# Moving the last three value tiles of a batch from the next step's head to the end of their own step, in a cross-attention and FFN kernel

## Chip, cores and metric

The kernel runs on one core of one Trainium2 chip. The metric is the device time of one launch in microseconds (us). Its median over three runs is 850.58 us (850.36 to 851.06).

## What is computed

One layer for 32 batches of 56 query rows (128 wide) and 1500 context rows (128 wide): a residual cross-attention with 16 heads of 8, then a residual feed-forward part with one expert. Cut to what matters here:

```python
k = split_heads(ctx @ Wk + bk); v = split_heads(ctx @ Wv + bv)
q = split_heads(layernorm(x) @ Wq + bq)
attn = softmax(einsum('bhqd,bhkd->bhqk', q, k) / sqrt(8))
x = x + merge_heads(einsum('bhqk,bhkd->bhqd', attn, v)) @ Wo + bo
h = relu(layernorm(x) @ W1[1] + b1[1])      # the gates put all weight on expert 1 in float32
x = x + h @ W2[1] + b2[1]
```

The softmax takes the row maximum off the scores before the exponential, and divides by the row sums at the end.

## The kernel before, in words

**Tiles and steps.** All five engines run hand-written programs that are held together by semaphores. The work goes in steps, one for each batch b, and a step works on three batches at once. For batch b it computes scores, exponentials and values; for b+1 the maxima of the scores (and the values' projection V); for b+2 the context's transposes (T) and the key projection (K). It also finishes batch b-1 (its sums, their inverse, the division). `steps` (line 209) runs step -1 and some first steps unrolled, then a loop with two steps per turn, then the last ones.

The 1500 keys are 12 tiles of 125. A step has four slots (0 to 3) of three key tiles. Each tile has two score units, one for each half of the heads, so a slot has units n = 0 to 5 and a step has 24 of them (numbered 0 to 23 below). A score unit is two matmuls (`score`, L486) into one of two PSUM banks.

**Who does what.** TensorE (PE) runs all matmuls in the order that `step` (line 522) writes out. ScalarE (ACT) takes the exponential of each score unit (`exponent`, L654), copies the V products (`store_v`, L663) and the transposed context (`store_ctx_t`, L669), and stores the high part of K (L677). VectorE (DVE) reduces the 24 maxima of a step (`reduce_max`, L830), splits the shift into three bfloat16 parts (`split_shift`, L836 to L848), copies the sums' accumulator (`store_acc`, L810) and stores the low part of K (L853). GpSimd (POOL) splits the context and packs queries; SyncE (SP) issues the DMAs that pack K.

**Waits that matter here.** All engines take their instructions in order.

- Score unit n (from 2 on) waits until exponential n-2 of its batch is done (line 484), because its PSUM bank is then free.
- `attend` (line 491) multiplies the probabilities of one key tile with the values: 24 matmuls of 32 or 17 columns of weights (L501). It waits for both exponentials of its tile.
- `score_max` (line 455) computes one block of scores for a maximum (L463). From the fourth of a batch on it waits until the maximum three before it is reduced, as there are three banks for them.
- `turn_sums` (L510) and `spread_inverse` (L518) bring the sums of batch b-1 into columns and their inverse into rows.
- `shift_rows` (L471) writes the shift of b+1 into rows 96 to 127 of two banks. It waits for `split_shift`, which waits for all 24 maxima. DVE and ACT each copy a half into `q_pack` (L874, L700), and scores 0 and 1 of the next step wait for these copies.

**The order around the change.** The last slot of step b runs on PE: scores 18 and 19, the sums of b-1 turned, values of tiles 6 to 8, scores 20 and 21, a V product, scores 22 and 23, the spread of the inverse, the shift rows, the last V product (place "late"). Slot 0 of step b+1 then runs scores 0 and 1, the values of tiles 9 to 11 of batch b, a maximum, score 2, a maximum, score 3, a maximum, T of two units, and so on. ACT, in its own order, runs exponentials 22 and 23, its half of the shift copy, the copy of the last V product, then exponential 0 of the next step.

The maxima are dealt out over places in a slot by two tables: `MX_PLACES` (line 84) names nine places, and `MX_COUNTS` (line 85) says for each of the four slots how many maxima stand in each place (6, 7, 7 and 4 before). Place "early" is at n = 4 ahead of the slot's T, K or V product, place 5 between scores 4 and 5. `MX_FIRST` derives from the table, and DVE's order follows it.

Of the kernel before, what the change touches and what calls it, by code (L numbers as in the profile page):

```python
# [42 lines left out]
def xattn_ffn_kernel(nc, x, ctx, Wk, bk, Wv, bv, Wq, bq, Wo, bo, W1, b1, W2, b2, out):  # L43
# [4 lines left out]
    KT = 12  # L48
# [24 lines left out]
    ST = 3  # L73
    SLOTS = KT // ST
    SU = 2 * ST
    LAST = SLOTS - 1
# [5 lines left out]


    MX_PLACES = (1, "sums", "attend", 2, 3, "early", 4, 5, "late")
    MX_COUNTS = ((0, 0, 0, 1, 1, 1, 1, 1, 1), (1, 0, 1, 1, 1, 0, 1, 1, 1), (1, 0, 1, 1, 1, 1, 1, 1, 0),
                 (1, 1, 1, 1, 0, 0, 0, 0, 0))
    MX_FIRST = [sum(sum(c) for c in MX_COUNTS[:s]) for s in range(SLOTS + 1)]
    assert MX_FIRST[-1] == MX
    K_LO_AT = {(1, 5): 0, (2, 0): 1, (2, 5): 2}
# [3 lines left out]
    with ExitStack() as es:  # L93
# [106 lines left out]
        def inside(b, d=0):  # L200

            return not isinstance(b.n, int) or 0 <= b.n + d < B
# [164 lines left out]
        def _(pe):  # L367
# [43 lines left out]
            def transpose_ctx(b, b2_, u):  # L411
                bank = T_UNIT[u]
                if u == 0:
                    pe.wait_ge(ctx_loaded[b2_.par], 16 * (b2_.k + 1))
                    if inside(b):
                        pe.wait_ge(v_stored, UN * (b.n + 1))
                    elif inside(b, 1):
                        pe.wait_ge(k_lo_stored, UN * b2_.n)
                elif u == 1 and inside(b, -2):
                    pe.wait_ge(attn_stored, b.n - 1)  # L420
                elif u == 2:
                    pe.wait_ge(ctxt_stored, UN * b2_.n + 1)
                for s in range(UT):
                    last = nc.tensor.transpose(ps[:, bank, KP * s:KP * s + KP],  # L424
                                               ctx_rows[:, b2_.par, UT * u + s], ident[0:KP, 0:KP])
                last.then_inc(ctx_transposed, 1)

            def project_k(b, b2_, u):
                if u < 2:
                    pe.wait_ge(ctxt_stored, UN * b2_.n + u + 2)  # L430
                else:
                    pe.wait_ge(k_lo_stored, UN * b2_.n + 1)
                cols = slice(UC * u, UC * u + UC)
                if not inside(b, 1):
                    mm(ps[:, K_UNIT[u], 0:UC], wk_sb[:], ctx_t[:, b2_.par, cols],
                       start=True, stop=True).then_inc(k_projected, 1)
                    return
                pe.wait_ge(c_hi_made, UN * (b2_.n - 1) + u + 1)
                mm(ps[:, K_UNIT[u], 0:UC], wk_lo[:], c_hi[:, cols], start=True, stop=False)  # L439
                mm(ps[:, K_UNIT[u], 0:UC], wk_hi[:], c_hi[:, cols], start=False, stop=False)  # L440
                pe.wait_ge(c_lo_made, UN * (b2_.n - 1) + u + 1)
                mm(ps[:, K_UNIT[u], 0:UC], wk_hi[:], c_lo[:, cols], start=False, stop=True).then_inc(k_projected, 1)  # L442
# [12 lines left out]
            def score_max(b1_, n):  # L455
                c, p = n // PAIRS, n % PAIRS
                if c == 0 and p % 2 == 0:
                    pe.wait_ge(q_packed[p // 2], 16 * PACKS * (b1_.n + 1))
                if c in (0, 2) and p % 2 == 0:
                    pe.wait_ge(k_packed[c // 2][p // 2], 16 * PACKS * (b1_.n + 1))  # L460
                if n >= len(X_BANK):
                    pe.wait_ge(max_reduced, MX * b1_.n + n - len(X_BANK) + 1)
                mm(ps[0:PC, X_BANK[n % len(X_BANK)], 0:UC], q_mx[:, b1_.par, p // 2, PC * (p % 2):PC * (p % 2) + PC],  # L463
                   k_pack[0:3 * R, b1_.par, p // 2, UC * c:UC * c + UC],
                   start=True, stop=True).then_inc(max_scored, 1)
# [25 lines left out]
            def attend(b, t):  # L491
                pe.wait_ge(exped, 2 * KT * b.n + 2 * t + 2)
                if t == 0:
                    pe.wait_ge(v_stored, UN * (b.n + 1))
                    if inside(b, -1):
                        pe.wait_ge(acc_stored, b.n)
                for i in (1, 0):
                    lo, hi = PAIR_COLS[i]
                    for j in range(G):

                        last = mm(ps[R * j:R * j + hi - lo, O_BANK, PC * i:PC * i + PC], v_ext[:, b.par, t, j, lo:hi],  # L501
                                  probs[0:KP, 2 * (t % RING) + j // 2, GC * (j % 2) + PC * i:GC * (j % 2) + PC * i + PC],
                                  start=(t == 0 and i == 1), stop=(t == KT - 1), skip_group_check=True)
                last.then_inc(av_done, 1)
# [9 lines left out]
            def spread_inverse(bm):  # L514

                pe.wait_ge(sums_inverted, 2 * bm.n + 2)
                for i in range(2):
                    last = mm(ps[:, B_BANK, PC * i:PC * i + PC], inv_mask[:, i].rearrange("p j r -> p (j r)"),  # L518
                              ident[0:PC, 0:PC], start=True, stop=True)
                last.then_inc(inverse_spread, 1)  # L520

            def step(b, in_first=lambda: None):
                bm, b1_, b2_ = b.plus(-1), b.plus(1), b.plus(2)

                def maxima(slot, place):
                    if inside(b, 1):
                        at = MX_PLACES.index(place)
                        first = MX_FIRST[slot] + sum(MX_COUNTS[slot][:at])
                        for n in range(first, first + MX_COUNTS[slot][at]):
                            score_max(b1_, n)  # L530

                def products(slot, when):
                    if inside(b, 2):
                        for u in T_AT.get((slot, when), ()):
                            transpose_ctx(b, b2_, u)
                        for u in K_AT.get((slot, when), ()):
                            project_k(b, b2_, u)
                    if inside(b, 1):
                        for u in V_AT.get((slot, when), ()):
                            project_v(b, b1_, u)  # L540

                for slot in range(SLOTS):
                    for n in range(SU):
                        if n == 2:
                            maxima(slot, "sums")
                            if slot == LAST and inside(b, -1):
                                if inside(b, 2):
                                    pe.wait_ge(k_lo_stored, UN * (b2_.n + 1))
                                turn_sums(bm)
                            maxima(slot, "attend")  # L550

                            for t in range(ST):
                                if slot == 0 and inside(b, -1):
                                    attend(bm, KT - ST + t)
                                elif slot and inside(b):
                                    attend(b, ST * (slot - 1) + t)
                        if n == 4:
                            maxima(slot, "early")
                            products(slot, EARLY)
                            if slot in O_AT and inside(b) and not inside(b, 1):  # L560
                                project_rows(O_AT[slot], OUT_BANK[O_AT[slot]])
                        if n in MX_PLACES:
                            maxima(slot, n)
                        if inside(b):
                            score(b, SU * slot + n)
                    if slot == LAST and inside(b, -1):
                        spread_inverse(bm)
                    if slot == LAST and inside(b, 1):
                        shift_rows(b1_, 0)
                        shift_rows(b1_, 1)  # L570
                    products(slot, LATE)
                    maxima(slot, "late")
                    if slot == 1:
                        in_first()

            pe.wait_ge(qk_loaded, 16 * N_QK)
            steps(pe, step, in_first=lambda: queries(0, 1), after_first=rest)
            end = Batch((B - 1) // 2, (B - 1) % 2)
            for t in range(KT - ST, KT):
                attend(end, t)  # L580
            pe.wait_ge(attn_stored, B - 1)
            def transpose_rows(n):
                lo, hi = TB[n]
# [169 lines left out]
        def _(dve):  # L753
# [102 lines left out]
            def step(b, in_first=lambda: None):  # L856
                bm, b1_, b2_ = b.plus(-1), b.plus(1), b.plus(2)
                for slot in range(SLOTS):
                    if slot == 0 and inside(b, -1):
                        store_acc(bm)  # L860
                    for n in range(MX_FIRST[slot], MX_FIRST[slot + 1]):
                        at = slot, n - MX_FIRST[slot]
                        if at in K_LO_AT and inside(b, 2):
                            store_k_lo(b2_, K_LO_AT[at])
                            if K_LO_AT[at] == 1:
                                in_first()
                        if at == (LAST, sum(MX_COUNTS[LAST][:3])) and inside(b, -1):
                            invert_sums(bm)
# [80 lines left out]
```

## Time and profile before

| what | value |
|---|---|
| median of 3 runs | 850.58 us |
| the profiled execution's own time | 850.19 us |
| its span, first to last instruction | 848.2 us |
| mean granted TensorE clock in it | 0.992 of 2.4 GHz |
| busy share PE / DVE / ACT / POOL | 96% / 81% / 65% / 51% |
| instructions | 30679 |

The profile is of one execution; between its span and its own time lie some 2.0 us outside the first and the last instruction. Starts are counted from the first instruction. PE is the matmuls, PEld the weight loads that run beside them; a matmul's start is recorded, its end is modelled, so two matmuls that follow each other overlap in the rows, and the distance from start to start is what the work costs. A group such as "x48" is a run of records of one kind; one float32 matmul of `attend` has two records.

### The profile page before, as it was taken

The numbers are of one execution on the slowest core, as the hardware profiler recorded it, in microseconds if no ns is written. First come the engines' busy times: TensorE is split into PE (matmuls) and PEld (weight loads), VectorE is DVE, ScalarE is ACT, GpSimd is POOL, SyncE is SP. The second block draws the span as 40 slices with busy tenths as digits, with TensorE's granted clock in tenths as the row PEclk, the third lists the DMA queues.
The fourth block names the chain that finished last, engine by engine and source line by source line (L and its number), as shares of the span: only waits on it lengthen the run. The fifth ranks groups of instructions, "written<-read, shape, count | busy, mean of one in ns | idle before, by whom it ended". The sixth has DMA issues, their size and how long they took to land.

```text
span 848.2 us, 30679 instructions
## 1 busy us (share of the span) xinstructions
PE 817.0 (96%) x10541; PEld 700.7 (83%) x10541; DVE 682.9 (81%) x1354; ACT 552.5 (65%) x1116; POOL 436.7 (51%) x694
## 2 busy tenths in 40 slices
PE   3689999999999999999999999999999999999988
PEld 2368888888888888888888888888888888888875
DVE  4777888888888888888888888888888888888855
ACT  2437666767666667666666767676667676766663
POOL 6755555654446566544465655445656644555000
PEclk9979999999999999999999999999999999999999
DMA  4665555455555654555555445655554455555101
GB/s 141 157 152 128 154 139 143 133 143 139 142 150 131 159 132 129 144 139 143 148 148 141 132 122 135 156 147 147 146 139 131 128 146 140 148 131 125 32 3 44
DMA packets 58720, 112.12 MB, mean 132 GB/s; under 512 B 19490, under 2 KB 42404, under 8 KB 58692
## 3 DMA queue, kind: packets, MB, share of 16 engines
q1 hardware_dynamic: 46404, 100.72, 46.1%
q0 software_dynamic: 12288, 11.03, 5.2%
q8 instruction: 17, 0.28, 0.2%
q14 instruction: 11, 0.09, 0.0%
HBM read 26.02 MB, written 0.92 MB: 32 GB/s over the span
## 4 chain that ended last, share of the span: by engine, by line
PE 93%; DVE 2%; DMA 1%; POOL 1%; ACT 1%; issue 1%; SPq 0%; POOLq 0%
PE ps L463 24%; PE ps L486 20%; PE ps L501 19%; PE ps L451 11%; PE ps L424 5%; PE ps L442 3%; PE ps L439 2%; PE ps L440 2%; PE ps L471 2%; PE ps L518 2%; DMA ctx_rows<-in_ctx_dram 1%; PE ps L510 1%; PE ps L599 1%; PE ps L607 1%; DVE mx L830 1%; POOL q_mx L354 1%
## 5 line engine op out<-in xcount | busy, mean ns | idle before, releaser
L830 DVE TENSOR_REDUCE mx<-ps 112x1 f32<-112x500 f32 x768 | 475.0, 671 | 44.6 <-PE ps L463 39.1
L654 ACT ACTIVATE probs<-ps 125x448 f32<-125x448 f32 x768 | 379.2, 551 | 194.5 <-PE ps L486 193.4
L463 PE MATMUL ps<-k_pack,q_mx 96*112 96x500 f32 x768 | 321.8, 421 | 2.3 <-DVE mx L830 1.1
L486 PEld LDWEIGHTS ps<-q_pack,k_pack 128*125 128x125 f32 x1536 | 262.6, 188 | 31.7 <-ACT probs L654 5.9
L486 PE MATMUL ps<-q_pack,k_pack 128*125 128x224 f32 x1536 | 286.5, 279 | 1.7 <-ACT probs L654 1.7
L354 POOL DMA_DIRECT2D q_mx<-q_diag x384 | 189.8, 502 | 6.9 <-issue 6.2
L501 PE MATMUL ps<-probs,v_ext 125*32 125x112 f32 (+1 forms) x6144 | 173.7, 261 | 0.0
L463 PEld LDWEIGHTS ps<-k_pack,q_mx 96*112 96x112 f32 x768 | 135.8, 177 | 36.7 <-DVE mx L830 17.2
L501 PEld LDWEIGHTS ps<-probs,v_ext 125*32 125x32 f32 (+1 forms) x6144 | 141.3, 104 | 26.3 <-issue 22.0
L330 POOL CAST q_pack<-q_mx 96x896 fp32r<-96x896 f32 x32 | 29.7, 927 | 201.4 <-PE ps L486 196.6
L318 POOL TENSOR_TENSOR c_lo<-ctx_t,c_hi 128x500 fp32r<-128x500 f32 x93 | 117.8, 1267 | 17.4 <-POOL c_hi L315 17.4
L315 POOL CAST c_hi<-ctx_t 128x500 fp32r<-128x500 f32 x93 | 56.2, 604 | 112.7 <-ACT ctx_t L669 101.8
L451 PE MATMUL ps<-wv_sb,ctx_t 128*125 128x128 f32 x768 | 104.8, 280 | 0.0
L451 PEld LDWEIGHTS ps<-wv_sb,ctx_t 128*125 128x125 f32 x768 | 93.2, 191 | 3.1 <-issue 0.2
L677 ACT ACTIVATE k_hi<-ps,bk_sb 128x500 fp32r<-128x500 f32 x96 | 65.5, 682 | 27.8 <-PE ps L442 26.8
L853 DVE SCALAR_TENSOR_TENSOR k_lo<-ps,bk_sb,k_hi 128x500 fp32r<-128x500 f32 x96 | 70.5, 735 | 14.2 <-ACT k_hi L677 12.4
L663 ACT COPY v_ext<-ps 125x512 f32<-125x512 f32 x96 | 56.3, 587 | 29.2 <-PE ps L451 27.6
L669 ACT COPY ctx_t<-ps 128x500 f32<-128x500 f32 x96 | 53.2, 588 | 16.4 <-PE ps L424 12.8
L424 PE MATMUL ps<-ident,ctx_rows 125*128 125x125 f32 x384 | 52.8, 274 | 7.6 <-DMA ctx_rows<-in_ctx_dram 7.6
L424 PEld LDWEIGHTS ps<-ident,ctx_rows 125*128 125x128 f32 x384 | 44.6, 143 | 10.7 <-issue 8.2
L810 DVE COPY acc_sb<-ps 128x224 f32<-128x224 f32 x32 | 12.5, 392 | 41.8 <-PE ps L501 41.8
L442 PE MATMUL ps<-c_lo,wk_hi 128*128 128x500 f32 x93 | 36.5, 393 | 1.1 <-POOL c_lo L318 1.1
(91 smaller groups left out, 513.8 us busy)
## 6 DMA issues: line engine op xcount, KB each, us to landing
k_pack<-k_hi SPq DMA_DIRECT2D x256, 125.0 KB, 2.4
ctx_rows<-in_ctx_dram SPq DMA_DIRECT2D x32, 750.0 KB
k_pack<-k_lo SPq DMA_DIRECT2D x128, 125.0 KB, 2.4
k_pack<-k_hi SPq DMA_DIRECT2D x256, 62.5 KB, 2.0
q_mx<-q_diag POOLq DMA_DIRECT2D x384, 28.0 KB, 2.1
k_pack<-k_lo SPq DMA_DIRECT2D x128, 62.5 KB, 2.0
x_sb<-in_x_dram SPq DMA_DIRECT2D x1, 896.0 KB, 5.4
out_dram<-probs SPq DMA_DIRECT2D x3, 256.0 KB, 2.3
```

Of the source, the lines that this page charges most:

```text
L318: nc.gpsimd.tensor_tensor(c_lo[:, cols], ctx_t[:, b2_.par, cols], c_hi[:, cols].bitcast(F32), ALU.subtract).then_inc(c_lo_made, 1)
L354: pool.dma_start(q_mx[R * term:R * term + R, b2_.par, g].bitcast(F32), q_diag[R * g:R * g + R, part].rearrange("p i q -> p (i q)").bitcast ...
L424: last = nc.tensor.transpose(ps[:, bank, KP * s:KP * s + KP], ctx_rows[:, b2_.par, UT * u + s], ident[0:KP, 0:KP])
L442: mm(ps[:, K_UNIT[u], 0:UC], wk_hi[:], c_lo[:, cols], start=False, stop=True).then_inc(k_projected, 1)
L451: last = mm(ps[0:KP, V_UNIT[u], D * s:D * s + D], ctx_t[:, b1_.par, KP * t:KP * t + KP], wv_sb[:], start=True, stop=True)
L463: mm(ps[0:PC, X_BANK[n % len(X_BANK)], 0:UC], q_mx[:, b1_.par, p // 2, PC * (p % 2):PC * (p % 2) + PC], k_pack[0:3 * R, b1_.par, p // 2, U ...
L486: last = mm(ps[0:KP, S_BANK[half], GC * g:GC * g + GC], k_pack[:, b.par, 2 * half + g, KP * t:KP * t + KP], q_pack[:, b.par, 2 * half + g] ...
L501: last = mm(ps[R * j:R * j + hi - lo, O_BANK, PC * i:PC * i + PC], v_ext[:, b.par, t, j, lo:hi], probs[0:KP, 2 * (t % RING) + j // 2, GC * ...
L654: nc.scalar.activation(probs[0:KP, 2 * (t % RING) + half], ps[0:KP, S_BANK[half], 0:HALF], ACT.Exp, scale=SCALE).then_inc(exped, 1)
L677: nc.scalar.activation(k_hi[:, UC * u:UC * u + UC], ps[:, K_UNIT[u], 0:UC], ACT.Identity, bias=bk_sb[:]).then_inc(k_hi_stored, 1)
L830: vec.tensor_reduce(mx[:, n % PAIRS, n // PAIRS:n // PAIRS + 1], ps[0:PC, X_BANK[n % len(X_BANK)], 0:UC], AX.X, ALU.max).then_inc(max_redu ...
L853: vec.scalar_tensor_tensor(k_lo[:, cols], ps[:, K_UNIT[u], 0:UC], bk_sb[:], k_hi[:, cols].bitcast(F32), ALU.add, ALU.subtract).then_inc(k_ ...
```

## The change

The values of tiles 9 to 11 of batch b leave slot 0 of step b+1, where they stood between scores 1 and 2, and stand at the end of step b, after the spread of the inverse and ahead of the shift rows. The three calls after the loop, for the last batch, go, as the last step has them now. One maximum moves as well: place 5 of slot 0 loses its one, and place "early" of the last slot gets one, so the slots have 5, 7, 7 and 5.

```diff
     MX_PLACES = (1, "sums", "attend", 2, 3, "early", 4, 5, "late")
-    MX_COUNTS = ((0, 0, 0, 1, 1, 1, 1, 1, 1), (1, 0, 1, 1, 1, 0, 1, 1, 1), (1, 0, 1, 1, 1, 1, 1, 1, 0),
-                 (1, 1, 1, 1, 0, 0, 0, 0, 0))
+    MX_COUNTS = ((0, 0, 0, 1, 1, 1, 1, 0, 1), (1, 0, 1, 1, 1, 0, 1, 1, 1), (1, 0, 1, 1, 1, 1, 1, 1, 0),
+                 (1, 1, 1, 1, 0, 1, 0, 0, 0))
@@ step of the tensor engine @@
                             maxima(slot, "attend")
 
-                            for t in range(ST):
-                                if slot == 0 and inside(b, -1):
-                                    attend(bm, KT - ST + t)
-                                elif slot and inside(b):
+                            if slot and inside(b):
+                                for t in range(ST):
                                     attend(b, ST * (slot - 1) + t)
...
                     if slot == LAST and inside(b, -1):
                         spread_inverse(bm)
+                    if slot == LAST and inside(b):
+                        for t in range(KT - ST, KT):
+                            attend(b, t)
                     if slot == LAST and inside(b, 1):
                         shift_rows(b1_, 0)
                         shift_rows(b1_, 1)
...
             end = Batch((B - 1) // 2, (B - 1) % 2)
-            for t in range(KT - ST, KT):
-                attend(end, t)
             pe.wait_ge(attn_stored, B - 1)
```

## Rows read from the trace of the kernel before

**Rows 1.** The page, part 1: busy time, share of the span, instructions.

```profile
PE 817.0 (96%) x10541; PEld 700.7 (83%) x10541; DVE 682.9 (81%) x1354; ACT 552.5 (65%) x1116; POOL 436.7 (51%) x694
```

**Rows 2.** The page, part 4: the chain that ended last, by engine.

```profile
PE 93%; DVE 2%; DMA 1%; POOL 1%; ACT 1%; issue 1%; SPq 0%; POOLq 0%
```

**Rows 3.** Windows, steps 1 to 29: us, PE, PEld, DVE, ACT, POOL busy, PEclk.

```profile
77.75:782.52 704.77, 704.77 (x9425) 614.31 (x9426) 586.80 (x1129) 483.81 (x987) 386.85 (x609) 1.00 0.55 140
```

**Rows 4.** Waits: who waited for whom, us in total, times, longest us.

```profile
DVE acc_sb L810 <- PE ps L501: 41.8, 32, 2.4
...
PEld ps L463 <- DVE mx L830: 17.2, 85, 0.7
```

**Rows 5.** Timeline of PE across one step's end: start us, us, what.

```profile
416.08 1.04 PE L451 MATMUL ps<-wv_sb,ctx_t 128*125 128x128 f32 x8
416.88 0.77 PE L486 MATMUL ps<-q_pack,k_pack 128*125 128x224 f32 x4
417.49 0.60 PE L518 MATMUL ps<-ident,inv_mask 112*128 112x112 f32 x4
418.02 0.57 PE L471 MATMUL ps<-ident_bf,shift 112*32 112x112 bf16 x8
418.51 1.14 PE L451 MATMUL ps<-wv_sb,ctx_t 128*125 128x128 f32 x8
419.41 0.67 PE L486 MATMUL ps<-q_pack,k_pack 128*125 128x224 f32 x4
420.01 1.36 PE L501 MATMUL ps<-probs,v_ext 125*32 125x112 f32 x48
421.30 0.48 PE L463 MATMUL ps<-k_pack,q_mx 96*112 96x500 f32 x1
421.62 0.37 PE L486 MATMUL ps<-q_pack,k_pack 128*125 128x224 f32 x2
421.83 0.39 PE L463 MATMUL ps<-k_pack,q_mx 96*112 96x500 f32 x1
422.06 0.38 PE L486 MATMUL ps<-q_pack,k_pack 128*125 128x224 f32 x2
```

**Rows 6.** Timeline of ACT across the same step's end.

```profile
416.14 0.98 ACT L654 ACTIVATE probs<-ps 125x448 f32<-125x448 f32 x2 [2.04 <-PE ps L486]
417.16 0.59 ACT L663 COPY v_ext<-ps 125x512 f32<-125x512 f32 x1
417.64 0.99 ACT L654 ACTIVATE probs<-ps 125x448 f32<-125x448 f32 x2
...
419.69 0.59 ACT L663 COPY v_ext<-ps 125x512 f32<-125x512 f32 x1 [0.51 <-PE ps L451]
420.17 0.55 ACT L654 ACTIVATE probs<-ps 125x448 f32<-125x448 f32 x1
```

**Rows 7.** Timeline of ACT and PEld at the head of step 0.

```profile
56.16 0.55 ACT L654 ACTIVATE probs<-ps 125x448 f32<-125x448 f32 x1
...
56.77 0.28 PEld L486 LDWEIGHTS ps<-q_pack,k_pack 128*125 128x125 f32 x1 [0.38 <-ACT probs L654]
```

**Rows 8.** Timeline of ACT late in slot 0: exponentials 4 and 5.

```profile
424.15 1.00 ACT L654 ACTIVATE probs<-ps 125x448 f32<-125x448 f32 x2
```

**Rows 9.** Timeline of PEld there: weight loads of scores 6 and 7.

```profile
424.76 0.33 PEld L486 LDWEIGHTS ps<-q_pack,k_pack 128*125 128x125 f32 x2
...
425.20 0.18 PEld L486 LDWEIGHTS ps<-q_pack,k_pack 128*125 128x125 f32 x1
```

**Rows 10.** Timeline of DVE across the step's end and into slot 1.

```profile
416.56 0.18 DVE L836 TENSOR_REDUCE neg_max<-mx 112x8 f32<-112x24 f32 x1
...
417.72 0.19 DVE L848 CAST shift<-rest 112x8 bf16<-112x8 f32 x1
...
427.69 0.68 DVE L830 TENSOR_REDUCE mx<-ps 112x1 f32<-112x500 f32 x1 [0.73 <-PE ps L463]
```

**Rows 11.** The page, part 5: busy us, mean ns of one, idle before.

```profile
L501 PE MATMUL ps<-probs,v_ext 125*32 125x112 f32 (+1 forms) x6144 | 173.7, 261 | 0.0
```

## The prediction

> **What bounds the kernel now.** I read the busy shares first: PE is busy 96% of the span [rows 1], and the chain that ended last is 93% PE [rows 2]. Both are averages, so next come the windows: in steps 1 to 29 PE is busy in all 704.77 us, at a granted clock of 1.00 (2.4 GHz) [rows 3], which is 24.30 us a step. A busy PE is only one whose modelled matmul ends overlap, though, so from here I count distances between starts. In that currency the order on PE is the schedule, and it lengthens by what PE issues, by weight loads that come late, and by stretches in which one kind of matmul must leave the array before another kind enters. The waits say which engines can hold PE: maxima waiting for DVE's reductions cost 17.2 us in the whole run; DVE's own wait for the values of tiles 9 to 11 is long, 41.8 us in 32 times [rows 4], but that is idle time of an engine that is not the bound.
>
> One step's end shows the pattern that repeats 31 times, within some 0.1 us. Read each engine's rows side by side: PE's [rows 5], where the block of values (24 matmuls, 48 records) lies between scores 0 and 1 (419.41) and the first maximum (421.30); and ACT's [rows 6], where exponential 0 runs at 420.17 for 0.55, in the shade of that block.
>
> **What the change takes away at the step's head.** Score 2 needs exponential 0, for its bank. In the new order only scores 0 and 1 and one maximum stand ahead of it. The two scores take 419.41 to 420.01, 0.60, of which about 0.09 is the clearing of the array ahead of the block (the same excess shows behind the block: 0.32 from 421.30 to 421.62, against 0.23 from 421.83 to 422.06); a maximum takes 0.23 [rows 5]. So PE would be ready for score 2 at about 420.16, and for the second maximum 0.21 later, at 420.37. Exponential 0 can't come sooner: ACT copies the last V product first, from 419.69, which PE releases, and then runs it from 420.17 to 420.72 [rows 6]. The nearest row for the wait itself is step 0, which has no values at its head in the old order either: there exponential 0 ends at 56.16 + 0.55 = 56.71, and score 2's weights load at 56.77, after 0.38 of idle, released by ACT [rows 7]. So a load follows its exponential by 0.05, here at 420.77. What such a late load costs is seen at score 23: exponential 21 ends at 416.14 + 0.98 = 417.12, the load can go at 417.17, and the next product starts at 417.49 [rows 5, 6], 0.32 later. Score 2's next product, the second maximum, then starts at 420.77 + 0.32 = 421.09. It starts at 421.83 now [rows 5]. Taking out the block thus brings a lead of 0.74, not 1.46; 0.72 us is a new wait.
>
> **The maximum taken from place 5.** By PE's count it gives 0.23 back. But ACT paces the end of slot 0: exponentials 4 and 5 run as one piece from 424.15 to 425.15 [rows 8], the first ending 0.44 earlier, at 424.71, and the loads of scores 6 and 7 start at 424.76 and 425.20 [rows 9], both 0.05 behind. PE already takes them as they come. These exponentials follow two ACT copies of the transposed context, which move with the lead and with nothing else. So I take 0.03 for this maximum; the bounds are 0.23, if nothing holds score 6, and -0.10, if its load becomes a late one that costs as much as score 23's (0.10, below). The lead is then 0.77, and slots 1 to 3 keep it: DVE idles 0.73 for PE in slot 1 [rows 10], so its state there is set by PE's own times, and the waits of 17.2 us stay as they are.
>
> **What it adds at the step's end.** The new maximum ahead of the V product adds 0.23. Scores 22 and 23 lose the late load: their row is 0.77 long where the row of scores 0 and 1, also behind a V product, is 0.67 [rows 5]; so 0.10 goes back. The spread starts at 417.49 + 0.13 = 417.62, and the values follow it as the shift rows do now, 0.53 later (418.02 - 417.49), at 418.15. Tile 11 waits for exponential 23. The V copy at 417.16 and the exponentials behind it follow the V product by 0.23, so exponential 23 ends at 417.64 + 0.99 + 0.23 = 418.86 and releases at 418.91 [rows 6]. The block is 12 groups of four records: its first starts at 420.01 and its last at 421.37 - 0.26 = 421.11, a record being 0.261 long [rows 5, 11], so 1.10 us for 11 and a bit distances, 0.096 each. Tile 11 begins with the ninth group, at 418.15 + 8 x 0.096 = 418.92, and its weights, a group ahead, at 418.82. It may lose 0 to 0.09; I take 0.04.
>
> Behind the block come the shift rows. No row shows that passage. One bound is the clearing that the block pays now before the maximum, 1.29 from start to start. The other is one group's distance, so 1.10 + 0.10 = 1.20: the block itself passes between weights of 32 and 17 columns without any clearing, and the shift rows have 32 columns too. All clearing that I find lies at a change between narrow and wide weights, so I take 1.20; with 1.29 each step is 0.09 longer, and below 1.20 I see nothing, as the last group must still stream. The Trainium skill (TensorEngine Tiling (Array Packing), section Key Properties) says that changing the tiling mode drains TensorE while going to another tile of a mode does not; by it the passage is the short one, and a drain would add 2.8 us over the run (0.09 in 31 steps). The rows around the block agree with its first half; its second half, for this pair, no run shows yet.
>
> The shift rows thus start at 418.15 + 1.20 + 0.04 = 419.39, 1.37 later than now. DVE is no brake: the new maximum starts at 416.08, where the V product did, is there by 416.56, its reduction takes about 0.67, and the split 417.72 + 0.19 - 416.56 = 1.35 [rows 10], so the shift is ready at about 418.6, 0.8 ahead. SP and POOL lose nothing: what they wait for here is score 23, which is not behind the moved block. DVE's 41.8 us of waiting shrink, worth nothing on the path; what is late next is exponential 0.
>
> **The sum.** Per step +1.37 - 0.77 = +0.60 us; in parts, but for rounding: new wait 0.72, the maximum dealt over 0.23 - 0.03 = 0.20, tile 11's wait 0.04, less score 23's late load 0.10, less the clearing saved (0.09 into the block, 0.18 behind it). Over 29 steps that is +17.4. Steps 0, 30 and 31 I estimate: step 0 gains no lead at its head and pays the end, +1.3; in step 30, without T and K products, DVE paces slot 0 and starts sooner, about +0.2; step 31 has only the lead, cut to 0.4 as exponentials pace it. Together +18.5. The profiled execution took 850.19 us and would take 868.7; the median stands 0.39 above it, so 869.1. About 0.2% is what a measurement of this kernel can tell from no change.
>
> **Rivals.**
> 1. *The wait at score 2 does not bite, so the saved clearing remains: faster.* It needs exponential 0 to end 0.6 us sooner, near 420.1; that decides. Then a step is 0.60 - 0.72 = -0.12, 29 of them -3.5, and the ends +0.4: 847.5 us. For it: the two clearings are real, and VectorE starts its maxima 1 us sooner. Against it: ACT's order puts the V copy ahead, 420.1 is before exponential 0 even starts [rows 6], and step 0 shows the wait [rows 7]. Chance 0.05. A half-way case, within 0.2%, has 0.03.
> 2. *ACT does not pace slot 0; place 5's maximum is earned in full.* 0.20 less in each of 29 steps: 863.3 us. Rows 8 and 9 speak against it; for it, exponential 5 may move forward once score 5 does. Chance 0.14.
> 3. *The array clears between values and shift rows, and tile 11 waits in full.* 0.09 + 0.05 more in each of 31 steps: 873.4 us. For it: values are float32 and the shift rows bfloat16, a change no row inside the block has. Chance 0.18.
>
> **How the numbers follow.** My forecast, 866 to 872 around 869.1, has 0.55, and 0.05 is for something beyond 875. With rivals 2 and 3, 861 to 875 us holds 0.87 by these cases; I keep it that wide, as rivals 2 and 3 lie close to its ends. Slower by over 0.2%: 0.55 + 0.05 + 0.14 + 0.18 = 0.92; within: 0.03; faster: 0.05.
>
> **What would show it.** Right: score 2's weight load 0.05 behind exponential 0 in every step, some 0.7 us behind the maximum; PEld idle for ACT of about 20 us more in the waits; loads of scores 6 and 7 still at the ends of exponentials 4 and 5; no pause between values and shift rows; steps of 24.9 us. Wrong: score 2 starting straight behind the maximum, or steps of 24.3 or less.

## The result: slower by 2.9%

| | before | after |
|---|---|---|
| median, us | 850.53 (850.36 to 851.06, 4 runs) | 874.68 (874.06 to 875.61, 4 runs) |
| ratio of the times | 1 | 1.0292, 95% interval 1.0278 to 1.0306 |
| profiled execution, us | 850.19 | 875.61 |
| its span, us | 848.2 | 873.6 |

The kernel lost 24.15 us by the medians, where +18.5 was forecast. The same stretch as in [rows 3], steps 1 to 29, from the windows of the kernel after (us; busy PE, PEld, DVE, ACT, POOL; granted clock, DMA share, GB/s):

```profile
80.95:808.16 727.21, 709.13 (x9425) 607.92 (x9425) 609.37 (x1129) 483.37 (x986) 384.93 (x608) 1.00 0.53 136
```

A step takes 727.21 / 29 = 25.08 us in place of 24.30, at the same full clock. PE is idle for 18 us in it, where it had no idle time at all. The waits of the kernel after say for whom (us in total, times, longest), to be read against [rows 4] and against these lines of the kernel before:

```profile
DVE mx L830 <- PE ps L463: 39.1, 71, 3.0
...
PEld ps L486 <- ACT probs L654: 5.9, 22, 0.6
...
PEld ps L471 <- DVE shift L848: 3.8, 2, 3.4
```

The kernel after:

```profile
DVE mx L829 <- PE ps L463: 72.7, 161, 3.0
...
PEld ps L486 <- ACT probs L653: 37.4, 84, 0.9
...
PE ps L486 <- ACT probs L653: 16.3, 35, 0.7
...
PEld ps L471 <- DVE shift L847: 12.1, 16, 3.4
...
PE ps L471 <- DVE shift L847: 8.1, 16, 3.2
```

DVE's wait for the values is gone, and it waits longer for maxima instead: its 41.8 us of idle time were worth nothing. Scores wait for exponentials (L486 for L653) at the place that was forecast, but for 31.5 us more than before, where about 20 more was forecast: in the step shown below score 2's load waits 0.78 and score 6's another 0.24. The pair that was not forecast is L471 for L847: the shift rows wait for the last cast of the split 16 times, 2 before.

**The head of a step**, timeline of the kernel after, first PE, then ACT, then PEld (start us, us, what). Its shift rows started at 456.96:

```profile
458.34 0.68 PE L486 MATMUL ps<-q_pack,k_pack 128*125 128x224 f32 x4
458.86 0.38 PE L463 MATMUL ps<-k_pack,q_mx 96*112 96x500 f32 x1
459.71 0.48 PE L486 MATMUL ps<-q_pack,k_pack 128*125 128x224 f32 x2 [0.47 <-ACT probs L653]
460.03 0.39 PE L463 MATMUL ps<-k_pack,q_mx 96*112 96x500 f32 x1
```

```profile
458.62 0.58 ACT L662 COPY v_ext<-ps 125x512 f32<-125x512 f32 x1 [0.55 <-PE ps L451]
459.12 0.54 ACT L653 ACTIVATE probs<-ps 125x448 f32<-125x448 f32 x1
...
462.34 1.00 ACT L653 ACTIVATE probs<-ps 125x448 f32<-125x448 f32 x2
```

```profile
459.71 0.18 PEld L486 LDWEIGHTS ps<-q_pack,k_pack 128*125 128x125 f32 x1 [0.78 <-ACT probs L653]
...
462.95 0.29 PEld L486 LDWEIGHTS ps<-q_pack,k_pack 128*125 128x125 f32 x2 [0.24 <-ACT probs L653]
```

Exponential 0 ends at 459.12 + 0.54 = 459.66, score 2's weights load at 459.71, 0.05 behind, and the second maximum starts at 460.03, 3.07 behind the shift rows (421.09 - 418.02 = 3.07 was worked out). Further on, exponential 4 starts at 462.34; a piece of two lasts 1.00 with the first ending 0.44 before the second, at 462.90, and score 6's load follows at 462.95, now after 0.24 of idle: ACT paces the end of slot 0, as the rows of before [rows 8, 9] had it.

**The end of a step comes in two kinds.** In one the shift rows follow the values at once, 1.20 behind their start. PE, then DVE, then POOL, in the kernel after:

```profile
455.23 0.60 PE L518 MATMUL ps<-ident,inv_mask 112*128 112x112 f32 x4
455.76 1.36 PE L501 MATMUL ps<-probs,v_ext 125*32 125x112 f32 x48
456.96 0.56 PE L471 MATMUL ps<-ident_bf,shift 112*32 112x112 bf16 x8
```

```profile
456.00 0.18 DVE L847 CAST shift<-rest 112x8 bf16<-112x8 f32 x1
```

```profile
456.30 0.93 POOL L330 CAST q_pack<-q_mx 96x896 fp32r<-96x896 f32 x1 [7.07 <-PE ps L486]
```

In the other, one step earlier, the same three engines:

```profile
430.48 1.36 PE L501 MATMUL ps<-probs,v_ext 125*32 125x112 f32 x48
432.16 0.57 PE L471 MATMUL ps<-ident_bf,shift 112*32 112x112 bf16 x8 [0.33 <-DVE shift L847]
```

```profile
430.71 1.40 DVE L847 CAST shift<-rest 112x8 bf16<-112x8 f32 x1
```

```profile
430.62 0.93 POOL L330 CAST q_pack<-q_mx 96x896 fp32r<-96x896 f32 x1 [6.76 <-PE ps L486]
431.51 0.55 POOL L335 TENSOR_TENSOR q_diag<-q_hi,head_mask 128x224 fp32r<-128x224 f32 x1
432.03 0.55 POOL L335 TENSOR_TENSOR q_diag<-q_lo,head_mask 128x224 fp32r<-128x224 f32 x1
```

DVE's last cast, eight values in each partition, takes 1.40 us and not 0.18. POOL started its cast of the packed queries 0.09 ahead of it. The shift rows start 432.16 - 430.48 = 1.68 behind the values' start, 0.48 later than in the other kind. The two kinds alternate from step to step: in steps 0 to 28 every second last cast, 15 in all, takes about 1.40 us. The one of step 29 takes 0.95, and its shift rows come only 0.03 later than 1.20.

### The profile page after: what moved, and what is told of

Read it like the earlier page. It is cut to its first block, busy times and chain, and to the rows that moved or that the text cites. A ratio compares the mean times of both kernels' runs of the same rounds, so it can differ in the third digit from the quotient of the medians.

```text
span 873.6 us, 30651 instructions
## 1 busy us (share of the span) xinstructions
PE 823.6 (94%) x10541; PEld 694.9 (80%) x10541; DVE 712.0 (82%) x1354; ACT 552.1 (63%) x1116; POOL 435.2 (50%) x694
## 4 chain that ended last, share of the span: by engine, by line
PE 84%; DVE 9%; ACT 3%; POOL 2%; issue 2%; DMA 0%; ACTq 0%; DVEq 0%; POOLq 0%
PE ps L463 22%; PE ps L486 20%; PE ps L501 17%; PE ps L451 9%; PE ps L424 4%; DVE shift L847 2%; PE ps L439 2%; PE ps L442 2%; PE ps L440 2%; ACT probs L653 2%; DVE mx L829 2%; PE ps L471 2%; DVE ident_bf L782 1%; PE ps L510 1%; PE ps L598 1%
## 5 line engine op out<-in xcount | busy, mean ns | idle before, releaser
L829 DVE TENSOR_REDUCE mx<-ps 112x1 f32<-112x500 f32 x768 | 481.0, 671 | 73.5 <-PE ps L463 72.7
L653 ACT ACTIVATE probs<-ps 125x448 f32<-125x448 f32 x768 | 379.2, 552 | 170.4 <-PE ps L486 168.9
L486 PE MATMUL ps<-q_pack,k_pack 128*125 128x224 f32 x1536 | 285.7, 281 | 16.3 <-ACT probs L653 16.3
L486 PEld LDWEIGHTS ps<-q_pack,k_pack 128*125 128x125 f32 x1536 | 248.2, 188 | 61.1 <-ACT probs L653 37.4
L451 PEld LDWEIGHTS ps<-wv_sb,ctx_t 128*125 128x125 f32 x768 | 95.7, 190 | 4.3 <-issue 0.2
L699 ACT CAST q_pack<-ps 32x448 fp32r<-32x448 f32 x32 | 16.8, 524 | 44.6 <-PE ps L471 44.6
L873 DVE CAST q_pack<-ps 32x448 fp32r<-32x448 f32 x32 | 20.1, 630 | 25.9 <-PE ps L471 25.9
```

Of the source, the lines that this page charges most:

```text
L451: last = mm(ps[0:KP, V_UNIT[u], D * s:D * s + D], ctx_t[:, b1_.par, KP * t:KP * t + KP], wv_sb[:], start=True, stop=True)
L486: last = mm(ps[0:KP, S_BANK[half], GC * g:GC * g + GC], k_pack[:, b.par, 2 * half + g, KP * t:KP * t + KP], q_pack[:, b.par, 2 * half + g] ...
L653: nc.scalar.activation(probs[0:KP, 2 * (t % RING) + half], ps[0:KP, S_BANK[half], 0:HALF], ACT.Exp, scale=SCALE).then_inc(exped, 1)
L829: vec.tensor_reduce(mx[:, n % PAIRS, n // PAIRS:n // PAIRS + 1], ps[0:PC, X_BANK[n % len(X_BANK)], 0:UC], AX.X, ALU.max).then_inc(max_redu ...
```

## The experiments

Each ratio is to the kernel before in the same set of runs on the same chip; its median was 850.04 us beside kernels 1, 2, 3 and 5, and 850.03 beside the others.

**1. POOL's cast out of the way.** The kernel after, with one wait more:

```diff
                         pool.wait_ge(scored, 2 * KT * b.n)
+                        pool.wait_ge(shift_rowed, 2 * b.n + 2)
```

> The changed kernel, but GpSimd's cast of the packed queries also waits for the shift rows, so that it can't run beside VectorE's split of the shift. Theory A (GpSimd's cast holds VectorE's last small cast in every second step): every cast of the split takes 0.18 us, all steps take 24.8 us, about 867 us (16 steps x 0.5 less than 874.7). Rival B (the split comes late because its last maximum does, or what stretches it is TensorE's or ScalarE's traffic): casts of 1.4 us stay in every second step, about 874.5 us.

Measured: 867.27 us, ratio 1.0200 (1.0175 to 1.0225). Two of the split's casts, by the rows of the tile `shift` (durations in ns, minimum/median/maximum, then the first and the last start in us; the lines stand one further down than in the kernel after, so the last cast is L848 here):

```profile
L844 DVE CAST shift<-rest x32: 184/185/189, 53.3 to 821.1; 112x8 bf16<-112x8 f32 x32
...
L848 DVE CAST shift<-rest x32: 185/186/188, 53.7 to 821.5; 112x8 bf16<-112x8 f32 x32
```

The last cast in the kernel after:

```profile
L847 DVE CAST shift<-rest x32: 184/572/1406, 54.1 to 829.5; 112x8 bf16<-112x8 f32 x32
```

No cast is stretched any more, with the last maximum where it was and TensorE and ScalarE at the same work. Rival B falls. The ratio drops from 1.0292 to 1.0200, some 7.8 us, and the two intervals lie apart.

**2. The values moved alone:** the kernel after, with the table of maxima as before:

```diff
-    MX_COUNTS = ((0, 0, 0, 1, 1, 1, 1, 0, 1), ..., (1, 1, 1, 1, 0, 1, 0, 0, 0))
+    MX_COUNTS = ((0, 0, 0, 1, 1, 1, 1, 1, 1), ..., (1, 1, 1, 1, 0, 0, 0, 0, 0))
```

> The values alone moved, with the table of maxima as before. Theory A: the split ends before score 23 does, so GpSimd's cast, which score 23 releases, comes too late to hold it; shift rows follow the values at once in every step. What is left is the wait of score 2 for exponential 0 (0.72) less the clearing saved (0.27): 24.75 us a step, about 865 us. Rival B (the move of the values itself brings the pause ahead of the shift rows): steps of 24.75 and 25.3 in turn, about 873 us.

Measured: 864.13 us, ratio 1.0168 (1.0146 to 1.0190). Steps 1 to 29 and the last cast:

```profile
79.36:796.94 717.58, 704.03 (x9434) 614.50 (x9426) 588.17 (x1129) 483.41 (x986) 385.81 (x609) 1.00 0.54 138
```

```profile
L847 DVE CAST shift<-rest x32: 183/185/188, 52.3 to 817.9; 112x8 bf16<-112x8 f32 x32
```

717.58 / 29 = 24.74 us a step, 24.75 expected. So the move of the values costs 14 us by itself and stretches nothing; the hold comes with the maximum.

**3. The table of maxima alone:** the kernel before, with the new table:

```diff
-    MX_COUNTS = ((0, 0, 0, 1, 1, 1, 1, 1, 1), ..., (1, 1, 1, 1, 0, 0, 0, 0, 0))
+    MX_COUNTS = ((0, 0, 0, 1, 1, 1, 1, 0, 1), ..., (1, 1, 1, 1, 0, 1, 0, 0, 0))
```

> The table of maxima alone changed, with the values in slot 0 as before. Theory A: the split now runs while GpSimd's cast does, with nothing between the spread and the shift rows to cover it: the last cast is held for over 1 us in at least every second step, and shift rows wait 0.6 us in the others; about 1.1 us a step, 880 to 886 us. Rival B (no such hold, the split is only 0.65 later): 0.6 us a step, about 868 us. If the table were harmless: 850 to 853 us.

Measured: 889.80 us, ratio 1.0473 (1.0454 to 1.0493), 3.8 us beyond the expected band. This half of the change alone is worse than the whole. Its last cast, and the shift rows of one step:

```profile
L848 DVE CAST shift<-rest x32: 183/570/1406, 53.5 to 844.7; 112x8 bf16<-112x8 f32 x32
```

```profile
436.59 0.60 PE L518 MATMUL ps<-ident,inv_mask 112*128 112x112 f32 x4
438.81 0.57 PE L471 MATMUL ps<-ident_bf,shift 112*32 112x112 bf16 x8 [1.62 <-DVE shift L848]
```

With no values between the spread and the shift rows, all of the delay is a wait: the shift rows come 2.22 behind the spread where they came 0.53 behind it [rows 5]. In the whole change the values cover most of that. In the steps without the hold they come 0.99 behind it.

Most of the miss lies in two steps. Windows of one of them and of another step of the same kind, neither with the hold at its end:

```profile
335.35:361.74 26.39, 26.00 (x325) 22.52 (x325) 20.39 (x39) 16.43 (x34) 11.76 (x19) 0.94 0.48 124
387.87:412.67 24.80, 24.40 (x326) 21.07 (x326) 20.42 (x39) 16.43 (x34) 11.77 (x19) 1.00 0.51 131
```

TensorE's granted clock fell here: from 335.85 to 339.30 it is 0.54, close to the lower level of 1.2 GHz, right after PE had been idle for 1.61 us ahead of the shift rows. The same happened once more, from 591.58 on, and that step took 26.41. Together the two cost 3.2 us. Other steps follow an idle stretch of the same length at the full clock.

**4. The table alone, without the hold:** the kernel of experiment 3 with the wait of experiment 1.

> The table of maxima alone changed (values in slot 0), and GpSimd's cast of the packed queries waits for the shift rows. Theory A: without the hold the split is only 0.65 us later, of which the shift rows wait about 0.6 in every step: every cast of the split 0.18 us, steps of 24.9, about 868 us, 22 less than with the table alone. Rival B (something else stretches the casts): 885 to 890 us.

Measured: 867.50 us, ratio 1.0210 (1.0193 to 1.0227); every last cast takes 0.18 us:

```profile
L849 DVE CAST shift<-rest x32: 184/185/188, 53.5 to 822.1; 112x8 bf16<-112x8 f32 x32
```

So taking the hold away gave 889.80 - 867.50 = 22.3 us there, of which the two stretches at the lower clock are 3.2, as this kernel has none in steps 1 to 29; the later split by itself costs 17.5.

**5. ScalarE's order at the head.** The kernel of experiment 1, and ScalarE runs exponentials 0 and 1 ahead of its copy of the last V product:

```diff
                         if n == 4:
                             stores(slot, EARLY)
+                        if slot == 0 and n == 2 and inside(b):
+                            store_v(b.plus(-1), b, 2)
                         if inside(b):
                             exponent(b, SU * slot + n)
...
-                    if inside(b, 1):
+                    if inside(b, 1) and (slot, when) != (LAST, LATE):
                         for u in V_AT.get((slot, when), ()):
                             store_v(b, b1_, u)
```

> The kernel of the first run of this set, with one change more: ScalarE runs exponentials 0 and 1 of a step ahead of its copy of the last V product. Theory A (score 2 waits for exponential 0, which that copy holds up): exponential 0 ends 0.2 us sooner, score 2's load still follows it by 0.05, and the lead of 0.2 is kept in part or in full: 0.1 to 0.2 us a step, 861 to 864 us. Rival (something else than exponential 0 sets the pace of slot 0, so that its lead is lost again): 867 us as in the first run.

Measured: 862.50 us, ratio 1.0158 (1.0138 to 1.0178). ScalarE and PE at the head of one step, whose shift rows started at 449.45:

```profile
451.40 0.98 ACT L654 ACTIVATE probs<-ps 125x448 f32<-125x448 f32 x2 [0.84 <-PE ps L487]
452.27 0.59 ACT L663 COPY v_ext<-ps 125x512 f32<-125x512 f32 x1
```

```profile
452.00 0.37 PE L487 MATMUL ps<-q_pack,k_pack 128*125 128x224 f32 x1 [0.27 <-ACT probs L654]
```

Exponential 0 starts 451.40 - 449.45 = 1.95 behind the shift rows, against 459.12 - 456.96 = 2.16 in the kernel after, and score 2 moves with it, from 2.75 to 2.55. Per step 0.19 of the 0.2 is kept (24.65 against 24.84 us in experiment 1, from 714.99 and 720.36 us for 29 steps). The copy ahead of exponential 0 is part of what score 2 waits for.

**6. The head's wait covered.** The kernel after, with four maxima in the last slot; two maxima and one unit of transposes go between scores 1 and 2, and ScalarE copies that unit ahead of exponential 2:

```diff
-    EARLY, LATE = 0, 1
-    T_AT = {(0, EARLY): (0, 1), (0, LATE): (2,)}
+    EARLY, LATE, HEAD = 0, 1, 2
+    T_AT = {(0, HEAD): (0,), (0, EARLY): (1,), (0, LATE): (2,)}
...
-    MX_COUNTS = ((0, 0, 0, 1, 1, 1, 1, 0, 1), ..., (1, 1, 1, 1, 0, 1, 0, 0, 0))
+    MX_COUNTS = ((0, 0, 2, 0, 1, 1, 1, 0, 1), ..., (1, 1, 1, 1, 0, 0, 0, 0, 0))
...
                             maxima(slot, "attend")
+                            products(slot, HEAD)
...
+                        if n == 2:
+                            stores(slot, HEAD)
                         if n == 4:
                             stores(slot, EARLY)
```

> The values moved to the step's end, four maxima in the last slot as before, and the wait of score 2 covered: two maxima and one unit of transposes stand between scores 1 and 2, and ScalarE copies that unit ahead of exponential 2. Theory A (score 2's wait is the whole loss of moving the values, and ScalarE's queue from the V copy on paces slot 0): score 2 waits 0.1 us or less, the transposes' copy fills a gap in ScalarE's queue, exponential 4 comes 0.4 us sooner, about 24.3 us a step, 848 to 852 us. Rival (the values at the end cost by themselves, whatever covers the head): 862 to 866 us.

Measured: 848.40 us, ratio 0.9974 (0.9959 to 0.9988): faster than the kernel after, and than the kernel before by a little (0.26%, near the 0.2% that can be told from no change). Steps 1 to 29, and PE at the head of one step:

```profile
80.86:783.70 702.84, 702.84 (x9433) 611.33 (x9426) 583.15 (x1129) 479.50 (x986) 386.62 (x609) 1.00 0.55 140
```

```profile
445.72 0.68 PE L486 MATMUL ps<-q_pack,k_pack 128*125 128x224 f32 x4
446.24 0.62 PE L463 MATMUL ps<-k_pack,q_mx 96*112 96x500 f32 x2
446.69 0.60 PE L424 MATMUL ps<-ident,ctx_rows 125*128 125x125 f32 x4
447.09 0.48 PE L486 MATMUL ps<-q_pack,k_pack 128*125 128x224 f32 x2
```

PE is busy throughout again, and a step takes 24.24 us, against 24.30 before. So the values at the step's end are no loss in themselves. What the move took from the head was cover. ScalarE's order changed with it, though, and no run separates the two.

**7. The last V product and the values change places:** the kernel after, with the table of maxima as before, the last V product ahead of the shift rows and the values behind them.

```diff
-                    if slot == LAST and inside(b):
-                        for t in range(KT - ST, KT):
-                            attend(b, t)
+                    products(slot, LATE)
                     if slot == LAST and inside(b, 1):
                         shift_rows(b1_, 0)
                         shift_rows(b1_, 1)
-                    products(slot, LATE)
+                    if slot == LAST and inside(b):
+                        for t in range(KT - ST, KT):
+                            attend(b, t)
...
+                    stores(slot, LATE)
                     if slot == LAST and inside(b, 1):
                         act.wait_ge(shift_rowed, 2 * b1_.n + 2)
                         copy(*shift_copy(b1_, 1)).then_inc(shift_stored[1], 1)
-                    stores(slot, LATE)
```

> The last V product goes ahead of the shift rows and the values of tiles 9 to 11 behind them, just ahead of scores 0 and 1; ScalarE copies V ahead of its shift copy; four maxima in the last slot. Theory A: the V copy no longer stands between score 0 and exponential 0, which comes 0.5 us after score 0 starts; score 2 waits 0.4 us in place of 0.7, and the clearing stays saved: 24.4 to 24.5 us a step, 853 to 857 us. Rival (the V copy is not what holds exponential 0): 24.75 us a step, 864 us as with the values alone moved.

Measured: 855.68 us, ratio 1.0062 (1.0041 to 1.0082). The expected band held, and its rival, 864 us, falls: exponential 0 starts 0.60 behind score 0 (447.26 and 446.66 in one step), against 0.78 in the kernel after (459.12 and 458.34).

**8. The same, with three maxima between scores 0 and 2:**

```diff
-    MX_COUNTS = ((0, 0, 0, 1, 1, 1, 1, 1, 1), ..., (1, 1, 1, 1, 0, 0, 0, 0, 0))
+    MX_COUNTS = ((1, 0, 1, 1, 0, 1, 1, 0, 1), ..., (1, 1, 1, 1, 0, 0, 0, 0, 0))
```

> As the run before, with two of slot 0's maxima moved up, so that three stand between scores 0 and 2. Theory A: they fill the wait of score 2, but ScalarE paces the rest of slot 0 from exponentials 1 and 2 on, so that little of it reaches the step: 24.3 to 24.5 us a step, 850 to 857 us. Rival (TensorE's own order is the bound in slot 0): the wait filled in full, 24.0 to 24.1 us a step, 842 to 845 us.

Measured: 854.22 us, ratio 1.0045 (1.0029 to 1.0062). Two more maxima in the wait gave some 1.5 us (the intervals overlap), not the 10 or more of the rival: TensorE's order alone is not the bound there. That ScalarE's pace is, and that experiment 6 did better because it put work at the head that ScalarE needs too, fits these times but was not shown apart.

## Why the prediction was right in its direction and too small in its size

- **The head.** The wait of score 2, its place (0.05 behind exponential 0) and its price stood as worked out; the second maximum starts 3.07 behind the shift rows, to the hundredth. Experiments 5 and 6 show that it is a wait for exponential 0: it shortens when that comes sooner and costs nothing when it is covered. Rival 1 falls.
- **The maximum from place 5.** ScalarE does pace slot 0: score 6's load is still 0.05 behind exponential 4, now with 0.24 of idle. Experiments 1 and 2 differ by this maximum's place, GpSimd's wait aside, and by 0.10 a step (24.84 and 24.74): the 0.23 and -0.10 of the step's end leave 0.03 for place 5, the value taken. Rival 2 falls.
- **The passage from values to shift rows** takes 1.20 from start to start where nothing else waits, the value taken. So no clearing shows between the block's last weights (17 columns, float32) and those of the shift rows (32 columns, bfloat16). Rival 3 falls. The Trainium skill (TensorEngine Tiling (Array Packing), section Key Properties), by which a change of the tiling mode drains TensorE and a change of the tile alone does not, agrees with this 1.20. Tile 11 did not wait, where 0.04 was forecast.
- **The ends.** Step 30 grew by 0.24 us, from 22.13 (782.52 to 804.65) to 22.37 between its shift rows, where 0.2 was forecast; step 31 and what follows it shrank by 0.48, where 0.4 was. Step 0 grew by 1.59, from 25.03 to 26.62, where 1.3 was, and the hold is in it. The first shift rows came 1.61 later (52.72, now 54.33), and the sum has no term for that; in the experiments' profiles they come anywhere between 52.57 and 55.41, so one profile can't lay it to the change.
- **The step that failed** is "DVE is no brake" with "SP and POOL lose nothing" beside it. I moved the split 0.65 later and left its 1.35 as it was, and I asked of POOL only whether its work would be late, not what it would now run beside. Score 23 releases POOL's cast of the packed queries. Before, that was after the split was over: the last cast started at 417.72 and ended 0.25 ahead of POOL's cast, 418.16. The new maximum pushed the split into it. In every second step POOL is first by 0.09 and holds DVE's last cast for over a microsecond; in the others DVE is done by some 0.1, 0.78 ahead of the shift rows, where 0.8 was forecast. Taking the hold away gives 867.27 us, and +17.2 on 850.04 against +18.5 forecast: without this one term the sum stands, 1.3 us too high. POOL's cast in the step of [rows 5] and the split's casts over the whole run, both of the kernel before:

```profile
418.16 0.93 POOL L330 CAST q_pack<-q_mx 96x896 fp32r<-96x896 f32 x1 [6.66 <-PE ps L486]
```

```profile
L844 DVE CAST shift<-rest x32: 184/185/1365, 50.6 to 803.9; 112x8 bf16<-112x8 f32 x32
```

- **A row of before had it.** The hold happened once in the kernel before, ahead of step 0. DVE, then POOL:

```profile
50.58 1.36 DVE L844 CAST shift<-rest 112x8 bf16<-112x8 f32 x1
51.98 0.47 DVE L846 TENSOR_TENSOR rest<-rest,shift 112x8 f32<-112x8 f32 x1
```

```profile
50.45 0.93 POOL L330 CAST q_pack<-q_mx 96x896 fp32r<-96x896 f32 x1 [2.70 <-DMA q_mx<-q_diag]
51.35 0.55 POOL L335 TENSOR_TENSOR q_diag<-q_hi,head_mask 128x224 fp32r<-128x224 f32 x1
51.87 0.55 POOL L335 TENSOR_TENSOR q_diag<-q_lo,head_mask 128x224 fp32r<-128x224 f32 x1
```

  A maximum of 1365 ns beside a median of 185, in the line of the whole run above, pointed there. I read the medians.

Open: why POOL's cast starts some 0.4 us later in one of the loop's two steps than in the other, which decides who is first. The kernel before has the same two values, 0.14 and 0.54 behind the shift rows by turns. In experiment 1, where the cast follows the shift rows, they are gone: it comes 0.73 behind them in the steps of the loop. So they don't belong to the cast itself; more is not shown.

## What to carry to other kernels

When work is taken out of a place, ask what ran in its shade: here the first exponential of a step, behind a ScalarE copy, and the block's 1.29 us hid 0.72 of waiting. When a chain of short VectorE instructions moves, look at what GpSimd runs at its new time, and read the longest duration of each instruction beside the median. A move that loses may still hold a gain once its old place has other cover (experiment 6), and by experiments 6 and 8 the cover seems to have to be work that the waiting engine's supplier can use as well.

## What the hardware showed that I had not expected

- **GpSimd's instructions hold VectorE's cast and subtraction between SBUF tiles, and for longer than one of them.** DVE's cast of 0.18 us that started 0.09 behind POOL's took 1.40 us and ended at 432.11, not at the end of POOL's cast (431.55) but behind that of the instruction after it (432.06), while a third ran from 432.03. A subtraction of 0.17 us took 0.47 beside such a third one (51.98, above). The Trainium skill (SBUF — State Buffer, section SBUF: two separate sides) says that the port pair that VectorE and GpSimd share is locked for a whole instruction by whoever starts first and that the other one blocks fully. These rows agree that the later one blocks; the wait went over two instructions. VectorE's copy that reads PSUM (L874) was not held: it took 0.63 us in all its 32 times, beside the same POOL cast too (418.16 to 419.09 in the step of [rows 5]):

```profile
418.43 0.63 DVE L874 CAST q_pack<-ps 32x448 fp32r<-32x448 f32 x1 [0.52 <-PE ps L471]
```

- **Shift rows and values can interleave.** In experiment 7 the first values start between two of the shift rows' matmuls. By the kernel's code the shift rows write partitions 96 to 127 and the first values partitions below 96; that this is why they can was not tested:

```profile
445.01 0.42 PE L471 MATMUL ps<-ident_bf,shift 112*32 112x112 bf16 x5
445.23 0.30 PE L501 MATMUL ps<-probs,v_ext 125*32 125x112 f32 x3
445.27 0.26 PE L471 MATMUL ps<-ident_bf,shift 112*32 112x112 bf16 x2
```
